# Plain first-pair products and a new order of the narrow layers in an eight-core transformer block

### Which function is being tuned?

```python
# x, ctx: 32 x 64 x 256, taken by the four layers as rows of tokens or as channels
# layer 0: two wide cross attentions (16 heads of 128, one extra key and value), then an MLP
x = x + cross_attention(layer_norm(x), ctx)      # wq, wk, wv, wo, bias_k, bias_v
x = x + cross_attention(layer_norm(x), ctx)
x = x + gelu(layer_norm(x) @ w_fc1 + b_fc1) @ w_fc2 + b_fc2
# layer 1: grouped attention over ctx, 32 heads of 8, 8 key heads
x = layer_norm(grouped_attention(x, ctx) @ Wo + bo + x) * gamma + beta
# layer 2: attention between channels, x and ctx as 64 x 256 maps
x = Wo @ (softmax(Mn(x)^T Mm(ctx)) over Ml(ctx)) + bo + x
# layer 3: 16 heads of 16
x = x + self_attention(layer_norm(x), masked)
x = x + cross_attention(layer_norm(x), ctx)
x = x + gelu(layer_norm(x) @ w1 + b1) @ w2 + b2
```

### What does the change do?

Opening: pair 0's keys, queries and values are plain fp32 products of the raw weights and the whole activations. Its first three parts are no longer split, and the first loads are issued in another order. The value rows of pairs 0 and 1 come as one small load, are subtracted on one partition by GpSimd, spread over the partitions by one product with ones, and copied out by ScalarE; they were two broadcasts of 256 KB. Pair 1's scores stand before pair 0's weights are turned.

Boundaries: of the turned columns of a normalised tile, VectorE takes the second half (`share_tile_columns`), from a bank of its own, and ScalarE the first.

Narrow layers: the product of the last layer's value bias with its output weights is made once, in layer 1, for both attentions, and added to the bias rows by GpSimd. Layer 2 makes the last layer's first keys and queries. In the last layer, tile 0's output, sum, normalisation and queries stand before tile 1's end, and the first scores of cross attention before the second tile's turn. VectorE lowers the last unit of cross attention. The counts of fillers change, most of them down.

```diff
-HIGH_FIRST = (0, 0), (0, 1), (0, 2), (1, 0), (0, 3), (1, 1), (1, 2), (1, 3)
-LOW_FIRST = (0, 0), (0, 1), (0, 2), (1, 1), (1, 2), (1, 3)
+HIGH_FIRST = (1, 0), (1, 1), (1, 2), (0, 3), (1, 3)
+LOW_FIRST = (1, 0), (1, 1), (1, 2), (0, 3)
...
+def share_tile_columns(core, dve, m, t):
+    dve.wait_ge(core.turned, NT * m + t + 1)
+    own, at = slice(t * P, (t + 1) * P), GAIN_OF[m] * CH + 1
+    dve.tensor_scalar(core.whole[:, 1, own], second_turned(core, m, t), col(core, "gain", at), col(core, "shift", at),
+                      ALU.mult, ALU.add).then_inc(core.whole_done if t == NT - 1 else core.tile_done, 1)
...
         sp.dma_start(core.ctx_cols[:], dram["ctx_cols"]).then_inc(core.ctx_in, 16)
+        fetch_part(core, sp, 0, 0)
         sp.dma_start(core.x[:], dram["x_rows"]).then_inc(core.x_in, 16)
+        sp.dma_start(core.cols[:], dram["cols"]).then_inc(core.small_in, 16)
         sp.dma_start(core.ident[:], dram["ident"]).then_inc(core.small_in, 16)
-        fetch_part(core, sp, 0, 1)
-        fetch_part(core, sp, 0, 2)
-        fetch_part(core, sp, 1, 0)
-        fetch_part(core, sp, 0, 3)
+        for w, i in ((0, 2), (0, 1), (1, 0), (1, 1), (1, 2), (0, 3), (1, 3)):
+            fetch_part(core, sp, w, i)
...
+    def first_keys(pe):
+        pe.wait_ge(core.first_in[0][0], 16)
+        pe.wait_ge(core.ctx_in, 16)
+        wk = whole_part(core, 0, 0, "p (h c d) -> p h c d", h=HP, c=CH)
+        for h in range(HP):
+            for ch in range(CH):
+                last = pe.matmul(bank(core, BANK_K)[:, h * TOK:(h + 1) * TOK], wk[:, h, ch, :], core.ctx_cols[:, ch, :], start=ch == 0, stop=ch == CH - 1)
+        last.then_inc(k_made, 1)
...
+    def spread_first_shifts(pe):
+        pe.wait_ge(ones_done, 1)
+        pe.wait_ge(first_shift_done, 1)
+        pe.matmul(bank(core, BANK_C), ones[:], first_shift[:].rearrange("p s n -> p (s n)"), start=True, stop=True).then_inc(shifts_made, 1)
...
-                for i in range(12):
-                    pe.matmul(bank(core, BANK_T)[:, 0:P], weight_t[0][:, 0, 0], weight_t[0][:, 0, 0], start=True, stop=True)
-                keys(pe, 0)
+                zeros(pe, 13)
+                first_keys(pe)
+                spread_first_shifts(pe)
+                first_values(pe, 0)
                 pe.wait_ge(core.small_in, 32)
-                turn_norm(core, pe, TURN_LN1)
-                values(pe, 0)
-                queries(pe, 0)
+                for t in range(NT):
+                    turn_norm_tile(core, pe, TURN_LN1, t)
+                first_values(pe, 1)
+                first_queries(pe)
                 keys(pe, 1)
                 scores(pe, 0)
             elif s == 1:
                 queries(pe, s)
                 values(pe, s)
+                scores(pe, s)
                 turn_weights(pe, s - 1)
+                keys(pe, s + 1)
+                attend(pe, s - 1)
+            elif s == 2:
+                queries(pe, s)
+                turn_weights(pe, s - 1)
+                values(pe, s)
+                attend(pe, s - 1)
                 scores(pe, s)
-                attend(pe, s - 1)
+                output(pe, s - 2)
...
+    def value_rows_tensor(pe):
+        for n in range(2):
+            await_block(core, pe, L3_BLOCK + n)
+            wo = whole_part(core, L3_BLOCK + n, 3, "p (c n) -> p c n", c=CH)
+            for ch in range(CH):
+                last = pe.matmul(bank(core, BANK_ROWS)[:, n * D:(n + 1) * D], col(core, "l3_bv", n * CH + ch).to_broadcast([P, P]), wo[:, ch, :],
+                                 start=ch == 0, stop=ch == CH - 1)
+        last.then_inc(value_rows_made, 1)
...
-    WARM = (2, 2, 4, 2), (6, 4, 4, 2)
+    WARM = (0, 0, 4, 0), (1, 3, 4, 3)
...
         else:
+            scores(0)
             values_tensor(pe, 1, 0)
+            stay_warm(core, pe, BANKS_T[0], 3)
+            turn_norm_tile(core, pe, TURN_LN4, 1)
...
+        if n == 0:
+            output(0)
+            attend(2)
+            attend(3)
+            stay_warm(core, pe, BANKS_T[1], 8)
             turn_norm_tile(core, pe, TURN_LN4, 0)
-            values_tensor(pe, 1, 1)
+            turn_rows(1)
             await_first_tile(core, pe, TURN_LN4)
             queries_tensor(pe, 0)
...
-        value_bias(0)
-        output(0)
-        pe.wait_ge(t_done, (n + 1) * UNITS)
-        value_bias(1)
-        turn_rows(1)
-        stay_warm(core, pe, BANKS_T[0], 3)
-        output(1)
```

More of the change, by code:

```diff
@@ L128, in __init__ @@
         self.w_hi_done, self.w_lo_done = sem("w_hi_done"), sem("w_lo_done")
-        self.apart_done = {(0, 3): sem("w_lo_done0_3"), (1, 0): sem("w_lo_done1_0")}
+        self.apart_done = {(1, 3): sem("w_lo_done1_3")}
+        self.first_whole, self.first_hi = ([sem(f"first_{x}{c}") for c in range(CH)] for x in ("whole", "hi"))
         self.raw_used = {}
+        self.first_used = []
         self.freed = {}
@@ L193, in fetch_block @@
     elif before >= 0:
-        if before < FIRST:
+        if before == 0:
+            for made in core.first_used:
+                sp.wait_ge(made, 1)
+            await_low(core, sp, before, PARTS - 1)
+        elif before < FIRST:
             for i in range(PARTS):
@@ L304, in turn_tile, with normalise_x_tile, second_turned, turn_norm_tile @@
     last.then_inc(core.turned, 1)
+def normalise_x_tile(core, dve, n, t):
+    normalise_tile(core, dve, n, t, core.x, core.rows, core.rows_done)
+def second_turned(core, m, t):
+    own = slice(t * P, (t + 1) * P)
+    return bank(core, SECOND_TURN[m])[:, own] if (m, t) in SHARED else turned_bank(core)[:, 1, own]
+def turn_norm_tile(core, pe, m, t):
+    pe.wait_ge(core.rows_done, NT * GAIN_OF[m] + t + 1)
+    own = slice(t * P, (t + 1) * P)
+    for c, target in enumerate((turned_bank(core)[:, 0, own], second_turned(core, m, t))):
+        last = pe.transpose(target, core.rows[:, t, c * P:(c + 1) * P], core.ident[:])
+    last.then_inc(core.turned, 1)
 def turn(core, pe, m, source, ready, tiles_before):
@@ L311, in turn @@
         turn_tile(core, pe, source, t)
[L314 to L320, removed]
 def stay_warm(core, pe, at, times):
@@ L458, in wide_attention @@
     key_shift = sb("key_shift", [P, ATT * HEADS])
+    ones, first_rows, first_shift = sb("ones", [1, P]), sb("first_rows", [1, 2, FIRST, HP * HD]), sb("first_shift", [1, FIRST, HP * HD])
+    ones_done, first_rows_in, first_shift_done, shifts_made = (sem(x) for x in ("ones_done", "first_rows_in", "first_shift_done", "shifts_made"))
     values_raw = [sb(f"values_raw{i}", [P, 2, HP * HD]) for i in range(RAW)]
@@ L516, in gpsimd @@
             if boundary(s) and s > 0:
+                invert_tile(core, pool, LN2, 0)
+                pool.wait_ge(core.rows_done, NT * GAIN_OF[TURN_LN2] + 1)
                 split_low_part(core, pool, s + 2, 0)
-                for t in range(NT):
-                    invert_tile(core, pool, LN2, t)
+                invert_tile(core, pool, LN2, 1)
                 pool.wait_ge(core.h_lo_done, CH * (SPLIT_OF[TURN_LN2] + 1))
@@ L669, in tensor @@
                 scores(pe, s)
-                if s > 1:
-                    output(pe, s - 2)
+                output(pe, s - 2)
         output(pe, ALL_PAIRS - 2)
@@ L716, in scalar @@
             if s == 0:
-                take_columns(core, act, 0)
                 split_high(core, act, 1, 0)
-                split_high(core, act, 0, 3)
+                take_first_columns(core, act)
+                split_high(core, act, 1, 1)
                 take_queries(act, 0)
-                for i in range(1, PARTS):
-                    split_high(core, act, 1, i)
+                for w, i in HIGH_FIRST[2:]:
+                    split_high(core, act, w, i)
                 continue
@@ L769, in scalar @@
         take_weights(act, ALL_PAIRS - 1)
+        for i in range(2):
+            split_high(core, act, MLP0_BLOCK + 1, i)
         take_attended(act, ALL_PAIRS - 1)
@@ L1350, in attend @@
             last.then_inc(a_made, 1)
-        for t in range(NT):
-            turn_weights(t * HB)
-            turn_weights(t * HB + 1)
-            if t == 0:
-                scores_tensor(pe, 1)
-            attend(t * HB)
-            attend(t * HB + 1)
-            if t == 0:
-                last_layer["keys_tensor"](pe)
-                stay_warm(core, pe, 4, 8)
-            else:
-                last_layer["turn_first"](pe)
-                stay_warm(core, pe, 4, 6)
+        turn_weights(0)
+        stay_warm(core, pe, 5, 3)
+        turn_weights(1)
+        attend(0)
+        attend(1)
+        scores_tensor(pe, 1)
+        stay_warm(core, pe, 4, 6)
+        last_layer["turn_first"](pe)
+        turn_weights(2)
+        await_first_tile(core, pe, TURN_LN3)
+        last_layer["keys_queries_tensor"](pe, 0, 0)
+        turn_weights(3)
+        last_layer["keys_queries_tensor"](pe, 1, 0)
+        attend(2)
+        attend(3)
     def early_scalar(act):
@@ L1652, in tensor @@
         else:
+            scores(0)
             values_tensor(pe, 1, 0)
```

(161 more changed lines are left out.)

337 lines of the change are left out of this document (219 added, 118 removed).

### What did one profiled run look like?

How to read it: one execution, slowest core, us unless ns; L and a number is a source line. 1 busy time by engine, 2 the same in 40 slices (tenths; PEclk the granted TensorE clock), 3 DMA queues, 4 the chain that set the end, 5 groups by cost and what they waited for, 6 DMA issues and landing times.

```text
span 280.6 us, 5945 instructions; the slowest of 8 cores (277.0 to 280.6 us)
## 1 busy us (share of the span) xinstructions
PE 257.2 (92%) x2316; PEld 234.0 (83%) x2316; DVE 163.9 (58%) x370; ACT 148.2 (53%) x329; POOL 149.5 (53%) x145
## 2 busy tenths in 40 slices
PE   7497999999997999999997999899989799889996
PEld 7486999999997889999987988699768678777895
DVE  2755555455456456455464794784674783594542
ACT  1355856656772477656645534473253682474431
POOL 0129987997774767787751692471110353648300
PEclk9779999999999999999999999999999999999999
DMA  6883995965775225543233030000300000400001
GB/s 101 251 302 97 311 301 179 216 224 207 228 230 190 86 103 192 184 155 111 99 114 128 2 149 0 2 1 4 133 16 2 0 2 2 149 2 0 4 0 37
DMA packets 8378, 31.69 MB, mean 113 GB/s; under 512 B 928, under 2 KB 1568, under 8 KB 5664
## 3 DMA queue, kind: packets, MB, share of 16 engines
q1 hardware_dynamic: 8064, 30.97, 33.8%
q10 hardware_dynamic: 288, 0.36, 1.1%
HBM read 31.07 MB, written 0.26 MB: 112 GB/s over the span
## 4 chain that ended last, share of the span: by engine, by line
PE 70%; DVE 13%; POOL 6%; ACT 4%; issue 3%; DMA 3%; SPq 0%; DVEq 0%; POOLq 0%; ACTq 0%
PE ps L96 14%; PE ps L97 12%; PE ps L98 12%; PE ps L595 6%; POOL w_lo L219 4%; PE ps L326 3%; DMA raw<-in_weights 3%; PE ps L575 3%; DVE score L1742 3%; PE ps L1088 2%; DVE narrow_top L1744 2%; DVE score L1734 2%; PE ps L1079 2%; PE ps L1629 1%; PE ps L1635 1%
## 5 line engine op out<-in xcount | busy, mean ns | idle before, releaser
L219 POOL TENSOR_TENSOR w_lo<-raw,w_hi 128x512 fp32r<-128x512 f32 x76 | 97.4, 1299 | 31.3 <-ACT w_hi L213 27.6
L213 ACT ACTIVATE w_hi<-raw 128x512 fp32r<-128x512 f32 x80 | 47.2, 627 | 2.4 <-DMA raw<-in_weights 2.0
L326 PE MATMUL ps<-ident 128*128 128x128 f32 x252 | 33.2, 278 | 0.0
L326 PEld LDWEIGHTS ps<-ident 128*128 128x128 f32 x252 | 30.4, 192 | 1.0 <-issue 0.7
L96 PE MATMUL ps<-h_hi,w_hi 128*128 128x256 f32 x96 | 28.0, 291 | 1.5 <-POOL w_lo L219 0.9
L278 POOL TENSOR_TENSOR rstd<-spread,minus_half 128x1 f32<-128x1 f32 x14 | 8.3, 592 | 39.3 <-DVE spread L258 39.3
L98 PE MATMUL ps<-h_hi,w_lo 128*128 128x256 f32 x96 | 27.3, 284 | 0.0
L97 PE MATMUL ps<-h_lo,w_hi 128*128 128x256 f32 x96 | 27.2, 283 | 0.0
L686 ACT ACTIVATE q<-ps,cols 128x256 f32<-128x256 f32 x32 | 13.4, 470 | 22.3 <-PE ps L98 22.3
L819 DVE SCALAR_TENSOR_TENSOR c_lo<-ps,cols,c_hi 128x256 fp32r<-128x256 f32 x32 | 14.0, 478 | 18.3 <-ACT c_hi L710 18.3
L814 DVE TENSOR_TENSOR v<-ps,value_shift 128x512 f32<-128x512 f32 x16 | 11.1, 691 | 22.8 <-PE ps L98 20.9
(11 more groups left out here) (174 smaller groups left out, 672.8 us busy)
## 6 DMA issues: line engine op xcount, KB each, us to landing
raw<-in_weights SPq DMA_DIRECT2D x21, 1024.0 KB, 5.3
values_raw<-in_value_rows SPq DMA_DIRECT2D x16, 256.0 KB, 6.5
raw<-in_weights SPq DMA_DIRECT2D x7, 256.0 KB, 8.6
row<-in_row SPq DMA_DIRECT2D x1, 512.0 KB, 8.9
row<-in_row SPq DMA_DIRECT2D x1, 384.0 KB, 7.8
row<-in_row SPq DMA_DIRECT2D x1, 288.0 KB, 6.2
raw<-in_weights ACTq DMA_DIRECT2D x1, 256.0 KB, 7.8
ctx_cols<-in_ctx_cols SPq DMA_DIRECT2D x1, 256.0 KB, 6.8
```

What stands on the lines that cost most here:

```text
L213: act.activation(core.w[w % RING][0][:, i, :], core.raw[w % RAW][:, i, :], ACT.Copy).then_inc(core.w_hi_done, 1)
L219: engine.tensor_tensor(lo[:, i, :], core.raw[w % RAW][:, i, :], hi[:, i, :].bitcast(F32), ALU.subtract).then_inc(core.apart_done.get((w, i ...
L326: pe.matmul(bank(core, at)[:, 0:P], core.ident[:], core.ident[:], start=True, stop=True)
```

### What were the times without the change?

| | |
|---|---|
| median of 3 runs | 282.99 us (282.71 to 284.61) |
| the profiled execution's own time | 282.39 us |
| its span, slowest core | 280.6 us (277.0 to 280.6 over the cores) |
| TensorE busy | 257.2 us, 92% of the span |
| VectorE busy | 163.9 us, 58% |
| ScalarE busy | 148.2 us, 53% |
| GpSimd busy | 149.5 us, 53% |
| DMA | 31.69 MB, mean 113 GB/s |
| largest shares of the chain that ended last | TensorE 70%, VectorE 13%, GpSimd 6% |

### What was predicted before the run?

The prediction took TensorE, busy 92% of the span, as the bound, with gains in its gaps: 4 us opening, 2 us value bias, 3 us overlap, 9 us off 283 us. It predicted 274.5 us, range 268 to 280.5 us.

### Faster or slower?

The kernel now needs 3.0% less time.

The changed kernel took 274.61 us, the median of 4 runs (273.81 to 276.66). The kernel before took 283.34 us beside it. The ratio is 0.9697, 95% interval 0.9633 to 0.9761: 8.7 us less. The profiled execution took 276.66 us, the longest of the four, with a span of 274.9 us. Executions in which two or more cores showed a mean granted clock under 0.90, and which took some per cent longer, are left out of every time and ratio here.

The account below looks back on a forecast made before the run.

Parts of the forecast that it names:

- Value bias: Last layer: bias products of 1.06 and 0.86 us, twice, leave TensorE's attention ends; of about 3.8 us perhaps 2 us count.
- Overlap: Last layer: tile 0's sum, normalisation and queries run while tile 1 is still attended, about 3 us off.
- VectorE's chain of masking and maxima: Cross attention in the last layer: this chain stays and limits the gain from tile 0's overlap; no size of its own.
- Opening: Kernel start to pair 2: earlier first product, better clock and shorter GpSimd queue, less 0.9 us for plain products; net 4 us.
- The first product 1.3 us earlier: Opening: unsplit weights need no halves, so about 1.3 us of the 2.98 us idle before the first product goes.
- GpSimd's list 2 us shorter: Opening, pair 2's first product: three halves and a 256 KB broadcast leave GpSimd's queue, 2 us off.
- The clock in the opening: About 11 to 18 us: some 3 us lost to a lower clock; a shorter gap ahead brings half back, 1.5 us.
- Boundaries: Other layer boundaries: shared columns and reordered waits give 1 us, offset by 1 us of new waits.
- The way to slower: Narrow layers: some twenty fillers go, the clock drops, the opening gains nothing: 288 us; slower by over 1% had chance 0.05.

### Why the prediction came out right, and where it was wrong inside

The forecast was 274.5 us and the time 274.61 us. Its sum was 4 us from the opening, 2 us from the value bias, 3 us from tile 0's overlap, and nothing net elsewhere. The opening gave about 1 us, and parts with no term of their own gave some 3 us. They compensated, so the closeness is luck; the direction and the last layer as a place of gain are not.

**The main cause: the last layer.** Its two attentions together took 46.9 us before and 40.8 us after, on every one of the eight cores: 6.1 us less, where the time fell by 8.7 us. Putting tile 0's turn and queries for cross attention behind tile 1's output again cost 1.9 us net in these stretches (276.8 against 274.6 us of time). Putting the value bias products back beside the outputs cost 2.5 us in them and gave 0.6 us back in the last MLP, 1.9 us net (276.6 us). Both times have intervals that overlap the changed kernel's; the stretches agree within 0.1 us over the cores with full clock. The rest of the 6.1 us, some 1.7 us, was not isolated: the early output, sum and normalisation of tile 0, the first cross scores ahead of tile 1's turn, the last unit lowered by VectorE instead of GpSimd, and the changed counts of fillers stand in it together.

**Value bias, forecast 2 us: 1.9 us.** The forecast took 3.8 us of bias products off TensorE and let half of it count, as the second product filled a wait in part. With the products put back the two attentions grew by 1.5 and 1.0 us, and the last MLP gave 0.6 us back. The size is right, but the giving back had a cause that the forecast did not name, below.

**Overlap, forecast 3 us: 1.9 us for the turn and the queries.** Cross attention gained 2.9 us by them and self attention lost 0.95 us, because tile 1's output waited behind tile 0's queries; the forecast named no such price. What tile 0's early output, sum and normalisation give on top was not measured, so the whole of this term stays open. The forecast also said that VectorE's chain of masking and maxima stays and limits the gain. It stays, and starts 1.2 us after the last sum begins instead of 4.7 us. It limits less than before: on the slowest core before, the chain of waits ran over VectorE alone from 243.2 to 253.1 us, and after it runs over TensorE and ScalarE until 241.3 us, where VectorE had waited 0.49 us for scores, and over VectorE only to 244.5 us.

**Opening, forecast 4 us: about 1 us. This step failed.** With the old opening alone put back the kernel took 275.5 us, and its interval overlaps that of the changed kernel. The gain was there on most cores: the end of the first wide attention came 2.95 us earlier on the median core. It was 0.2 us on the latest core of the profiled execution, and the latest core sets the time. On the latest cores (core 2 before, core 3 after) the score products of the first four pairs ended at 20.76, 25.55, 34.59 and 42.38 us before and at 20.62, 24.27, 32.56 and 42.07 us after. So the parts of the forecast went like this:

- The first product 1.3 us earlier: it came 2.3 us earlier (7.66 for 9.94 us), and the first scores 0.1 us earlier, because of ScalarE's order, below.
- GpSimd's list 2 us shorter, as three halves and a broadcast leave it: the three halves that are no longer made stood on VectorE's list, as the rows of core 2 before show, and GpSimd took over one half of pair 1 from VectorE. Only the two wide subtractions of value rows left it. The lead still grew to 2.0 us by the third scores, and GpSimd's order, below, took 1.7 us of it away.

```profile
9.19 0.69 DVE L219 TENSOR_TENSOR w_lo<-raw,w_hi 128x512 fp32r<-128x512 f32 x1 [0.30 <-ACT w_hi L213]
...
11.49 0.69 DVE L219 TENSOR_TENSOR w_lo<-raw,w_hi 128x512 fp32r<-128x512 f32 x1 [0.28 <-ACT w_hi L213]
...
12.77 0.69 DVE L219 TENSOR_TENSOR w_lo<-raw,w_hi 128x512 fp32r<-128x512 f32 x1
```

Two orders held the latest cores back:

- ScalarE's list put the high half of pair 1's keys, which waits for a load, ahead of pair 0's columns. On four cores of the profile it waited 1.9 to 2.4 us there, and TensorE idled 1.2 to 1.9 us before pair 0's queries. Exchanging the two entries brought the latest core's first scores from 20.7 to 18.2 us, and the time was 273.1 us.
- GpSimd's list put pair 1's last low half behind three halves of pair 2 and a value shift. So a raw buffer was released at 30.9 us, and ScalarE then waited 3.25 us for the next block with pair 3's queries behind it. Moving that half up brought the step between two pairs' scores from 9.5 to 7.8 us, and the time was 273.3 us.

Both times have intervals that overlap the changed kernel's. With both entries moved the time was 273.1 us again: on the latest core the load into the released buffer was then issued at 21.4 us and still landed only at 35.1 us, so there the load sets the time and not the order.

**The clock in the opening, forecast 1.5 us back: about that.** Before, three cores ran the stretch from 10 to 19 us at a mean granted clock of 0.62 to 0.72, and one at 0.87. After, only core 3 fell below 1.00, and only behind the 1.94 us idle that ScalarE's order caused. Half clock lasted from 11.0 to 17.9 us on the latest core before and from 15.9 to 19.3 us on the latest after. That is 3.4 us less of it, which by an estimate from these two stretches gives 1.7 us back. In the windows of core 3 the first number behind the length is the busy time of TensorE's products, and the last three are the granted clock, DMA share and GB/s:

```profile
14.00:15.00 1.00, 0.00 (x0) 0.02 (x1) 0.64 (x2) 0.97 (x3) 0.47 (x1) 1.00 1.08 356
15.00:16.00 1.00, 0.99 (x5) 0.85 (x6) 0.61 (x1) 0.88 (x2) 0.85 (x2) 0.94 1.04 404
16.00:17.00 1.00, 1.00 (x4) 0.81 (x3) 0.09 (x1) 0.00 (x0) 1.00 (x1) 0.50 0.92 381
17.00:18.00 1.00, 1.00 (x5) 0.81 (x4) 0.00 (x0) 0.06 (x1) 0.22 (x1) 0.50 0.72 291
```

0.50 is the 1.2 GHz level, 1.00 the 2.4 GHz level. The Trainium skill ("TensorE: Matmul & The Clock Gate", section "What's actually happening") says that a gate passes half of the clock's pulses to an array that has been idle; the trace agrees, with 0.50 behind the idle.

**Boundaries, forecast zero net: 1.8 us.** The first MLP's stretch fell by 1.0 us and grouped attention's by 1.2 us, channel attention's rose by 0.4 us. They kept these lengths in every experiment on cores with full clock, so neither the opening nor the two edits undone in the last layer make them. Which of the boundary edits does was not isolated.

**Given back in the last MLP: 0.75 us, and 2.35 us where the clock dropped.** The new order of GpSimd's list puts six low halves of MLP weights ahead of the last normalisation. The chain of waits of the changed kernel's slowest core:

```profile
244.54 1.04 POOL score L1925
245.58 8.28 POOL w_lo L227 x6
253.86 0.52 POOL rstd L286
...
254.40 0.42 DVE rows L297
...
254.87 0.69 PE ps L330 x2
255.56 3.12 PE ps L344 x16
```

The normalisation's input was ready at 252.9 us and GpSimd took it at 253.8 us, as the timeline of that core shows, so 0.9 us were waited:

```profile
252.78 0.15 DVE L266 TENSOR_SCALAR spread<-moments 128x1 f32<-128x1 f32 x1
...
253.81 0.55 POOL L286 TENSOR_TENSOR rstd<-spread,minus_half 128x1 f32<-128x1 f32 x1
...
254.87 0.69 PE L330 MATMUL ps<-ident,rows 128*128 128x128 f32 x2 [1.44 <-DVE rows L297]
```

TensorE idled 1.44 us ahead of the turn at 254.87 us, and the eight fillers L344 took 3.3 us at a granted clock of 0.60 where they take 1.8 to 2.0 us. This core's last stretch took 18.8 us, the others' 17.2 us. With the bias products back, the attention itself took longer: the sixth half was done at 255.2 us, the input was ready at 255.1 us, TensorE idled 0.84 us, and the stretch took 16.6 us. That is where the 0.6 us came from. Moving the halves alone was not tried.

**The way to slower that the forecast feared, a low clock in the narrow layers, came in part.** Before, no core had it behind 28 us, apart from the end of the kernel. The idle of 1.44 us ahead of the last MLP stands on every core of the changed kernel and of all its variants but the one with the bias products back. In these six profiles 9 of 48 cores had half clock behind it and a last stretch of 18.7 to 18.9 us instead of 17.2 us; with the bias products back and 0.84 us of idle none of eight had. So the same idle is followed by a fall on some cores only, at 1.6 us each, and in two of the six profiles such a core was the slowest. With tile 0's turn and queries late, three cores had it within cross attention too, which took 22.7 to 23.8 us there instead of 21.6 us. Whether the idle or the smaller number of fillers brings it was not isolated.

### What carries over to other kernels?

Cut every core's trace at the same instructions and compare stretch by stretch: a time that matches a forecast can rest on terms that are wrong both ways. Read from the lists which engine makes a thing before counting what its queue will gain. A gain in a stretch that depends on when loads land counts only if the core with the latest load has it. In a list that runs in program order, an entry that waits for a load belongs behind all entries whose inputs are already there; and what releases a buffer belongs ahead of what only uses spare time, as long as the load that follows is not itself the limit.

### What did the runs show that was not expected?

- The same load landed at different times on different cores. The high half that waits for pair 1's keys started at 13.82 us on core 3 and at 10.39 us on core 1 of one execution, with ScalarE waiting for the load on both, though the kernel is the same. The ends of the first wide attention spread with it, at 84.9 and 78.3 us.
- Two idle times of similar length had different ends: 1.94 us ahead of pair 0's queries on core 3 was followed by half clock to 19.3 us, 1.85 us on core 0 was not; its queries took 1.97 us against 2.90 us.
- VectorE's 128x512 addition of two tiles in SBUF (L1947) took 0.69 us alone, 1.04 us beside GpSimd's subtraction (L1925) and 1.69 us when GpSimd's 1.27 us bias addition began 0.13 us before it. The Trainium skill ("SBUF — State Buffer", section "SBUF: two separate sides") says that such an addition and a GpSimd instruction take a shared pair of ports by turns, each for its whole length. The trace agrees: 1.69 us is 1.00 us more than alone, and GpSimd's instruction had 1.14 us left to run.
